# One matmul fewer a row for a stacked last key tile, and expert numbers taken out of their word block by block

**Profiler page.** How to read it: one execution, slowest core, us unless ns; L and a number is a source line. 1 busy time by engine, 2 the same in 40 slices (tenths; PEclk the granted TensorE clock), 3 DMA queues, 4 the chain that set the end, 5 groups by cost and what they waited for, 6 DMA issues and landing times.

```text
span 1076.7 us, 24125 instructions
## 1 busy us (share of the span) xinstructions
PE 1024.9 (95%) x9610; PEld 819.4 (76%) x9610; DVE 692.0 (64%) x1239; ACT 449.2 (42%) x696; POOL 317.2 (29%) x226
## 2 busy tenths in 40 slices
PE   5999999999999999999999999999999966999996
PEld 5767886788679766977697779777976745889995
DVE  6899547655674577457645764577456675666664
ACT  5454334433443454344434443444344371333442
POOL 1000053215322522252226222622320002455542
PEclk9999999999999999999999999999999976999998
DMA  9665827762877377536873776377457699744442
GB/s 346 238 107 111 142 79 155 145 137 86 155 149 130 114 138 150 140 100 128 147 147 95 132 155 145 86 146 144 115 143 118 104 331 344 151 76 75 76 76 30
DMA packets 307531, 150.37 MB, mean 140 GB/s; under 512 B 276608, under 2 KB 296310, under 8 KB 306272
## 3 DMA queue, kind: packets, MB, share of 16 engines
q1 hardware_dynamic: 297248, 124.46, 52.6%
q0 software_dynamic: 10176, 24.39, 9.3%
HBM read 56.96 MB, written 23.61 MB: 75 GB/s over the span
## 4 chain that ended last, share of the span: by engine, by line
PE 86%; DVE 5%; DMA 5%; issue 2%; ACT 1%; SPq 1%; POOLq 0%; POOL 0%; ACTq 0%; DVEq 0%
PE ps L1127 58%; PE ps L1213 18%; PE ps L1217 9%; DMA arena<-arena 4%; DVE arena L791 1%; ACT arena L592 1%; DVE arena L852 1%; DVE arena L814 1%; DMA arena<-yn_rows_dram,arena 1%; DVE arena L801 0%; DMA arena<-in_x_dram 0%; DMA out_dram<-arena 0%; PE ps L1289 0%; PE ps L1265 0%; SPq L351 0%
## 5 line engine op out<-in xcount | busy, mean ns | idle before, releaser
L1127 PE MATMUL ps<-arena 128*128 128x169 f16 (+7 forms) x6570 | 708.7, 269 | 15.2 <-DVE arena L852 4.5
L1127 PEld LDWEIGHTS ps<-arena 128*128 128x128 f16 (+1 forms) x6570 | 528.5, 99 | 180.6 <-issue 8.0
L1213 PE MATMUL ps<-arena 128*128 128x256 f16 (+1 forms) x1936 | 225.9, 272 | 0.3 <-DMA arena<-arena 0.3
L617 ACT ACTIVATE arena<-arena,shift 128x1354 f32<-128x1354 f32 x88 | 125.4, 1425 | 214.5 <-DVE arena L814 183.3
L1213 PEld LDWEIGHTS ps<-arena 128*128 128x128 f16 (+1 forms) x1936 | 189.1, 98 | 25.9 <-issue 0.6
L801 DVE CUSTOM_DVE_ANT_0 arena<-ps,arena 128x1354 f32<-128x1354 f32 x88 | 137.6, 1564 | 98.0 <-PE ps L1127 64.2
L814 DVE TENSOR_TENSOR arena<-arena 128x1354 f16<-128x1354 f32 x88 | 146.7, 1667 | 57.2 <-DMA arena<-arena 28.3
L510 POOL TENSOR_TENSOR arena<-arena,wscale 128x1024 f32<-128x1024 f32 x32 | 62.6, 1957 | 407.9 <-DMA arena<-in_L_ffn_W_dram 328.0
L592 ACT ACTIVATE arena<-ps 128x676 f16<-128x676 f32 (+4 forms) x132 | 99.5, 760 | 197.8 <-PE ps L1127 196.7
L592 ACT ACTIVATE arena<-arena 128x1354 f16<-128x1354 f32 (+4 forms) x134 | 143.1, 1083 | 85.7 <-DMA arena<-arena 78.8
L852 DVE SCALAR_TENSOR_TENSOR arena<-ps,arena 128x678 f16<-128x678 f32 (+3 forms) x120 | 108.8, 915 | 106.5 <-ACT arena L592 106.4
(11 more groups left out here) (136 smaller groups left out, 328.1 us busy)
## 6 DMA issues: line engine op xcount, KB each, us to landing
arena<-in_L_ffn_W_dram SPq DMA_DIRECT2D x32, 512.0 KB, 4.4
w_split_dram<-arena POOLq DMA_DIRECT2D x32, 512.0 KB, 5.1
arena<-w_split_dram SPq DMA_DIRECT2D x8, 2048.0 KB, 11.9
arena<-in_adj_dram SPq DMA_DIRECT2D x1, 4062.0 KB, 17.9
arena<-arena SPq DMA_TRANSPOSE x217, 3.7
arena<-in_L_gnn_Wk_dram SPq DMA_DIRECT2D x4, 512.0 KB, 6.4
arena<-in_L_gnn_Wq_dram SPq DMA_DIRECT2D x4, 512.0 KB, 9.0
arena<-in_L_gnn_Wv_dram SPq DMA_DIRECT2D x4, 512.0 KB, 12.1
```

Source lines behind the costliest of these rows:

```text
L617: A.activation(prob[:, 0:N], logits, ACT.Exp, bias=shift[:], scale=1.0 / HALF, accum_out=col(sums, t)).then_inc(s["exp_done"], 1)
L1127: last = M.matmul(dst, lhs(a), rhs(b), start=start and n == 0, stop=stop and n == 2)
L1213: last = M.matmul(out_ps, probT[0:k, i % 2, 0, c * P:(c + 1) * P], vo[0:k, b, c, :], start=c == 0 and b == 0, stop=False)
```

**Starting point.**

| what | before |
|---|---|
| median of 3 runs | 1075.57 us (1074.06 to 1075.84) |
| the profiled execution: time, span | 1078.7 us, 1076.7 us |
| TensorE matmul, busy | 1024.9 us (95%) |
| VectorE, busy | 692.0 us (64%) |
| ScalarE, busy | 449.2 us (42%) |
| GpSimd, busy | 317.2 us (29%) |
| matmuls of `attend`, high (L1213), busy | 225.9 us, 1936 |
| matmuls of `attend`, low (L1217), busy | 120.2 us, 968 |
| mean granted clock of TensorE | 0.982 |

**Reference program.**

```python
N, D, H, E = 1354, 256, 8, 8                  # rows, width, heads, experts (top 2)
# graph attention; adj is both the added bias (twice) and the mask
q, k, v = heads(xn @ Wq), heads(xn @ Wk), heads(xn @ Wv)         # (H, N, D)
a = einsum('hnd,hmd->hnm', q, k) * D ** -0.5 + adj + adj
a = where(adj == 0, 0.0, softmax(where(adj == 0, -1e6, a)))
x = x + concat_heads(einsum('hnm,hmd->hnd', a, v)) @ Wout
# mixture of experts
gates, idx = top_k(layernorm(x) @ Wg + bg, 2)
y = sum_k softmax(gates)[k] * (gelu(yn @ W1[idx[k]] + b1) @ W2[idx[k]] + b2)
x = x + (y + yn)                               # yn = layernorm(x)
```

**Patch.** The last key tile has 74 rows and 54 empty ones. The 54 now hold the low part of the first 54 of the tile's values, against a second copy of the high probabilities of those keys; the remaining 20 low rows (`REST`) are stacked under the high values in the matmul on the low probabilities. Three transfers a head, issued by SyncE ahead of the head's first transposes, put the values in place; a copy on ScalarE and one on VectorE in each row tile put the probabilities in place. On TensorE the word of the next four blocks is loaded before the first of a quad's blocks, one number is taken out ahead of each of the second and third and two ahead of the fourth, and the first number is the last of the word before.

```diff
+MORE = P - TAIL          # 54
+REST = TAIL - MORE       # 20
+        vo_low = wo_s[:, 1, 0, :]
...
 turn(h, t), SyncE:
+                if t == 0:
+                    sp.wait_ge(s["proj_lo"], GROUPS * (h + 1))
+                    for dst, src in ((vo[TAIL:P, 0, T - 1, :], vo_low[0:MORE, :]), (vo[TAIL:TAIL + REST, 1, T - 1, :], vo_low[MORE:TAIL, :]),
+                                     (vo[0:TAIL, 1, T - 1, :], vo[0:TAIL, 0, T - 1, :])):
+                        sp.dma_start(dst, src).then_inc(s["vo_tail"], 16)
...
 probs_hi, ScalarE:
-                copy(prow[:, 0, 0:N], prob[:, 0:N], 1.0).then_inc(s["p_hi"], 1)
+                copy(prow[:, 0, 0:N], prob[:, 0:N], 1.0)
+                copy(prow[:, 0, N:NP], prob[:, NP - P:N - REST], 1.0).then_inc(s["p_hi"], 1)
...
 probs_lo, VectorE:
+                V.tensor_copy(prow[:, 1, N:N + REST], prow[:, 0, N - REST:N])
                 V.tensor_tensor(prow[:, 1, 0:N], prob[:, 0:N], prow[:, 0, 0:N], ALU.subtract).then_inc(s["p_lo"], 1)
...
 group, VectorE:
+                if k == GROUPS - 1:
+                    V.scalar_tensor_tensor(vo_low, src[:, 3, :], scale, hi[:, 3, :], ALU.mult, ALU.subtract)
+                    hi, lo, src = hi[:, 0:3, :], lo[:, 0:3, :], src[:, 0:3, :]
...
 attend, TensorE:
                 if t < 2:
-                    pe.wait_ge(s["proj_lo"], GROUPS * (h + 1))
+                    pe.wait_ge(s["vo_tail"], 48 * (h + 1))
...
-                rows = [P if c < T - 1 else TAIL for c in range(T)]
-                for c, k in enumerate(rows):
-                    for b in range(2):
-                        last = M.matmul(out_ps, probT[0:k, i % 2, 0, c * P:(c + 1) * P], vo[0:k, b, c, :], start=c == 0 and b == 0, stop=False)
+                for c in range(T):
+                    for b in range(2 if c < T - 1 else 1):
+                        last = M.matmul(out_ps, probT[:, i % 2, 0, c * P:(c + 1) * P], vo[:, b, c, :], start=c == 0 and b == 0, stop=False)
...
-                for c, k in enumerate(rows):
-                    last = M.matmul(out_ps, probT[0:k, i % 2, 1, c * P:(c + 1) * P], vo[0:k, 0, c, :], start=False, stop=c == T - 1)
+                for c in range(T):
+                    k, part = (P, 0) if c < T - 1 else (TAIL + REST, 1)
+                    last = M.matmul(out_ps, probT[0:k, i % 2, 1, c * P:(c + 1) * P], vo[0:k, part, c, :], start=False, stop=c == T - 1)
...
 quad, TensorE:
-                ahead = None
+                ahead = [e[4]]
                 for u in range(4):
                     j = 4 * i + u + 1
-                    if u == 2 and not last:
-                        ahead = experts_of(M, i + 1)
+                    if u == 0 and not last:
+                        word = word_of(M, i + 1)
+                    elif not last:
+                        ahead.append(expert_of(M, word, u))
+                    if u == 3 and not last:
+                        ahead.append(expert_of(M, word, 4))
                     block_H(j, e[u + 1], (u + 1) % 2)
                     block_O(j - 1, e[u], first and u == 0)
```

More of the change, by code:

```diff
@@ L68 @@
 S_G = 2.0 ** 10
-assert BLOCKS == 4 * QUADS + 1
+assert BLOCKS == 4 * QUADS + 1 and PG[2][1] == 4
 MASKED = -1.0e6
@@ L247, in build @@
             tail_zero masks_made masks_ready pads_ready prob_pad
-            wo_free wo_loaded wo_hi proj_done proj_hi proj_lo
+            wo_free wo_loaded wo_hi proj_done proj_hi proj_lo vo_tail
             qk_done logits_done shift_ready exp_done p_hi p_lo turned_hi turned_lo av_hi_done av_done recip_ready norm_ready acc_done
@@ L252, in build @@
             gate_in wg_hi wg_lo gate_done glog_ready top8_ready idx_ready idxf_ready gap_ready expgap_ready den_ready gate1_ready
-            gate_ready onehot_ready chosen_ready rank_done countsi_ready padi_ready padf_ready ends_ready
-            base_e_ready slot_e_ready pick_ready slotf_ready sloti_ready rowf_ready blockf_ready
+            gate_ready onehot_ready chosen_ready rank_done countsi_ready padf_ready ends_ready
+            base_e_ready slot_e_ready slotf_ready sloti_ready rowf_ready blockf_ready
             row_hot_ready block_hot_ready block_id_ready token_done spare_ready token_ready
@@ L310, in build, with word_of, expert_of @@
         adj_in = [sem(f"adj_in{k}") for k in range(len(ADJ))]
+        def word_of(eng, i):
+            return eng.value_load(block_expert[0:1, bass.ds(i, 1)], min_val=0, max_val=E ** 6 - 1)
+        def expert_of(eng, word, u):
+            return eng.snap((word // E ** u) % E, min_val=0, max_val=E - 1)
         def experts_of(eng, i, n=5):
-            word = eng.value_load(block_expert[0:1, bass.ds(i, 1)], min_val=0, max_val=E ** 6 - 1)
-            return [eng.snap((word // E ** u) % E, min_val=0, max_val=E - 1) for u in range(n)]
+            word = word_of(eng, i)
+            return [expert_of(eng, word, u) for u in range(n)]
         def token_rows(dram, view):
@@ L491, in _ @@
             pool.wait_ge(s["half_set"], 1)
-            gp.memset(prow[:, :, N:NP], 0.0).then_inc(s["prob_pad"], 1)
+            gp.memset(prow[:, 1, N + REST:NP], 0.0).then_inc(s["prob_pad"], 1)
             gp.memset(qT[:, :, :, N:QW], 0.0).then_inc(s["pads_ready"], 1)
@@ L974, in _ @@
             dve.wait_ge(s["countsi_ready"], 1)
-            V.tensor_scalar(padi, countsi, -P, None, ALU.bitwise_and).then_inc(s["padi_ready"], 1)
-            dve.wait_ge(s["padi_ready"], 1)
+            V.tensor_scalar(padi, countsi, -P, None, ALU.bitwise_and).then_inc(s["countsi_ready"], 1)
+            dve.wait_ge(s["countsi_ready"], 2)
             V.tensor_copy(padf, padi).then_inc(s["padf_ready"], 1)
@@ L984, in _ @@
             dve.wait_ge(s["slot_e_ready"], 1)
-            V.tensor_tensor(pick, one, slot_e.unsqueeze(1).to_broadcast([P, 2, T, E]), ALU.mult).then_inc(s["pick_ready"], 1)
-            dve.wait_ge(s["pick_ready"], 1)
+            V.tensor_tensor(pick, one, slot_e.unsqueeze(1).to_broadcast([P, 2, T, E]), ALU.mult).then_inc(s["slot_e_ready"], 1)
+            dve.wait_ge(s["slot_e_ready"], 2)
             V.tensor_reduce(slotf, pick, AX.X, ALU.add).then_inc(s["slotf_ready"], 1)
```

**Forecast.** The prediction took TensorE to bound the kernel where both halves of the change act. Its terms, 9.6 + 1.7 - 0.5 = 10.8 us, taken from 1075.6 us gave 1064.8 us, between 1061.5 and 1069.0 us.

**After the run.** Run time went down by 0.91%.

| | before | after |
|---|---|---|
| median | 1075.28 us (1074.06 to 1075.84) | 1065.97 us (1064.34 to 1067.87) |
| ratio | | 0.9909, 95% interval 0.9895 to 0.9922 |
| profiled execution's span | 1076.7 us | 1066.0 us |
| TensorE matmul, busy | 1024.9 us | 1015.5 us |
| matmuls of `attend`, high | 1936 | 1848 |

The time fell by 9.3 us by the medians, by 8.4 to 11.3 us by the interval of the ratio.

The account below looks back on a forecast made before the run.

Parts of the forecast that it names:

- 88 x 0.110 = 9.6 us, all on the path: Attention: stacking takes one of 33 matmuls, 0.110 us each, out of each of 88 rows, gaining 9.6 us.
- 0.5 us for these last rows: Last rows of the last head: TensorE has nothing left to overlap, so 0.5 us is charged against the gain.
- 2.4 us in all: Attention: TensorE waits only 2.4 us in 760 us, so its matmuls set the time.
- three small transfers a head would fit: Start of each head: transfers, one copy and split, and a 3.7 us transpose fit within 10.3 us, some 2 us spare.
- the strongest rival: Transfers delay first transposes, 1.5 us in 8 heads; expert-stage gaps add 3 us; ends near 1079 us; slower: chance 0.04.
- 0.376 us that was taken as a bound: Attention rows: ScalarE's added copy of 54 columns takes less than the 0.376 us of 128 columns.
- 1.7 us predicted: Expert stage: number work spread over four blocks hides behind queued matmuls, the word's load perhaps not; gain 1.7 us.
- TensorE's only waits of the expert stage: Expert stage: TensorE's only waits are five issue gaps, 2.4 us, where its sequencer loads the word and works out five numbers.

**Why the prediction held, and where its terms were off.**

The prediction was 1064.8 us (1061.5 to 1069.0), that is 10.8 us of gain, and 1065.97 us was measured, a gain of 9.3 us.

**The main cause is the matmul taken out of each row, and it is shown.** The kernel before with that one matmul dropped and nothing added ran 7.5 us faster (6.2 to 8.9). The stacking without the new order of the numbers ran 8.5 us faster (7.1 to 9.9). The stacking's copies and transfers with the matmul put back ran at the time of the kernel before (1077.14 against 1077.02 us). In the traces, the stretch from the end of the border between head 0 and head 1 to the last `scores`, 74 rows, took 719.8 to 721.1 us in the four kernels with 22 high matmuls a row and 711.4 to 711.8 us in the four with 21. Leaving out the 721.1 us of the kernel before, whose trace has a wait of 0.82 us in this stretch that no other has, that is 8.0 to 8.6 us, or 0.108 to 0.116 us a row, against 0.110 us read from the profile before.

**The step that failed: "88 x 0.110 = 9.6 us, all on the path".** With the matmul dropped and nothing added, 9.6 us lies outside the measured 6.2 to 8.9 us. The price of a matmul was right, the count of rows that pay was not. The last rows paid nothing: in the trace of that kernel the last `attend` waited 1.42 us for its transpose, in place of 0.35 us, and from the last `scores` to the low matmuls of the last `attend` it took 17.81 us in place of 17.17 us, although four high matmuls had gone. The changed kernel took 17.60 us there. The prediction charged 0.5 us for these last rows, put down to the additions; with the four rows' own 0.44 us, which it counted as gain, they cost 0.87 us in the changed kernel and 1.08 us in the one without any addition. At the border of head 0 and head 1 TensorE waits for a transpose and then for ScalarE and VectorE, 1.62 us before. The ten rows up to the end of that border (the second `attend` in it done) were worth 1.1 us by the count, and 0.5 to 0.8 us of it came in the kernel with the matmul only dropped. So the 74 rows between paid in full, the others in part or not at all. The warning stood in the profile before: waits of 1.6 and 0.8 us at borders of heads, which the prediction read as "2.4 us in all" and so as nothing. A wait small in the sum still marks a place where TensorE doesn't set the pace.

**The additions: beside the path by the times, not in the traces.** The kernel with all copies and transfers and the matmul put back was 0.3 us slower (0.8 us faster to 1.3 us slower). In its trace, though, the wait at the border was 2.57 us with a granted clock of 0.50 behind it, and from the first `attend` of head 0 to the end of the border it took 71.34 us, against 68.69 and 68.95 us in the two traces without the additions and with 22 matmuls. The changed kernel shows the same border: it waited 2.65 us, ran 24 matmuls in 3.40 us in place of 1.94 us at a clock down to 0.50, and ended the border at 131.56 us, where the kernel before had ended it at 130.11 us. So there all the gain of head 0 went, and 1.45 us more. The times don't show those 2.4 us of the additions, so the profiled executions can't stand for every run in this.

One part of it was found. In head 0 of the kernel before VectorE is busy for 47.6 of the 49 us from 58 to 107 us, and with its copies there the transpose that ends the wait left 0.5 to 1.4 us later, counted from the first `attend`; with the copies of head 0 left out it left as early as before. But it then took 7.3 to 7.5 us in place of 6.3 to 6.8 us, the wait was 2.10 us with 33 matmuls a row and 3.14 us with 32, and neither kernel was faster by its time than with the copies. Why it took longer, what the transfers and ScalarE's copy add, and in how many of the runs the border is stretched, is open.

**What the prediction said of the transfers.** It held that three small transfers a head would fit ahead of the first transposes, and feared as the strongest rival that they would hold these back by 1.5 us of TensorE's time a head. The first transposes did leave later: in head 0 the first one left at 54.50 us in place of 52.36 us, in head 1 at 164.78 us in place of 160.93 us. But TensorE had room: the first `attend` began at 60.84 us (61.16 us before) and at 170.09 us (169.03 us before), each right behind its three `scores`. The rival's 12 us did not come in any head. (Its sum should read 1079.8 us, 1064.8 + 12 + 3, and not 1079.) Each copy is short beside a row of 7 us: 0.232 us by its record on ScalarE, under the 0.376 us that was taken as a bound, and 0.17 us on VectorE.

**The numbers: 1.7 us predicted, some 1.2 us in the traces, none shown in the times.** The gaps at the places where TensorE's sequencer takes numbers sum to 2.3 to 2.8 us in the six traces that take five at once, and to 1.4 and 1.1 us in the two that spread them. Gaps of 0.2 to 0.4 us stay every four blocks, so the work is not hidden wholly. With the numbers' new order alone the ratio was 1.000 (0.9989 to 1.001): a gain of 1.2 us is just at the edge of the interval, 1.7 us is outside it, though the medians differ by 1.6 us (1075.43 against 1077.02 us).

The prediction also read these gaps as TensorE's only waits of the expert stage. Its rows begin at 930 us; a wait of 1.71 us for a DMA ends at 927.57 us, just ahead of them. The profiled spans differ by 10.7 us, more than the medians, and this place is part of it: the gap there was 1.71 us before and 0.88 us after, and 0.16 to 2.31 us in the other six traces, without regard to what was changed. A reader of only two traces would have put it down to the change.

**What to carry to other kernels.**

Where TensorE is busy 95% of the span, a matmul less is worth its spacing (here 0.110 us for 256 columns) times the rows between two places at which TensorE waits for another engine. Of the rows ahead of such a place about half the gain came here (0.5 to 0.8 of 1.1 us), and of the last ones before the stage ends nothing. Find those places first, however short their waits are. A matmul of 256 columns on a partly empty tile of 74 rows took as long here as one on 128, so the empty rows can carry another product, if the copies that fill them ride on engines with room; in head 0 VectorE had none.

**What the runs showed of the hardware.**

- Matmuls of 256 columns cost 0.109 us each, in groups that run over 128 rows and end with 74 or 94 (22 in 2.40 us, 21 in 2.29 us, 11 in 1.20 us).
- After waits of TensorE of 1.35, 1.62, 1.89 and 2.10 us at the border of head 0 and head 1 (one trace each) the granted clock stayed at 1.00; after waits of 2.57, 2.62, 2.65 and 3.14 us it was 0.50 for some 3 us, and 24 matmuls took 3.25 to 3.40 us in three of these four and 2.87 us in the last, in place of 1.94 us, by records whose ends are modelled. The Trainium skill, in "TensorE: Matmul & The Clock Gate", section "What's actually happening", describes two levels, 1.2 and 2.4 GHz, with the lower one for an engine that has been idle; the traces agree with it, as 0.50 and 1.00 are the levels seen and 0.50 came behind a wait.
- A copy of 20 columns on VectorE that follows another instruction at once takes 0.17 us by its record and pushes the next instruction back by 0.08 us; where it waits for a transpose, its record holds more (275 ns on average).
